# Last layer's inner norm moved from VectorE to GpSimd, with a new order of all steps

## Chip, cores and metric

The kernel runs on one core of a Trainium2 chip. The metric is the device time of one execution in microseconds (us), lower is better. PE is TensorE, DVE is VectorE, ACT is ScalarE, POOL is GpSimd, SP is the engine that only issues DMAs.

## What is computed

A decoder of two layers on x of 16 sequences x 128 positions x 128 features, in float32, with a layer norm after each of six blocks (mean and variance over the features, eps 1e-5, no weights). Cut to the blocks:

```python
x = ln(x + L0_attn(x))            # L: 16 heads of 8, content-to-position and position-to-content scores
x = ln(x + L0_xattn(x, ctx, ctx)) # R: retention against the context, decay matrix
x = ln(x + L0_ffn(x))             # F: gate/up/down, FP4 blocks of 16 quantised and dequantised
x = ln(x + L1_attn(x))            # A: causal, 64 heads of one feature
x = ln(x + L1_xattn(ctx, ctx, x)) # X: 16 heads, mask and window
x = ln(x + L1_ffn(x))             # M and E, below
# L1_ffn(x): a layer of its own inside
y = layernorm(x + mha(x), ln1_g, ln1_b)        # M: 16 heads
y = layernorm(y + moe(y), ln2_g, ln2_b)        # E: 8 experts, the chosen one per token; the inner norm
return y                                       # x + y goes through the last plain norm
```

The second of these two layernorms, with ln2_g and ln2_b, is the inner norm of this change. Its result is added to x, and the sum gets the final norm.

## The kernel before

The work is cut into steps. A step has an engine, a stage (one of the letters L, R, F, A, X, M, E, or setup), a kind ("xT", "qk", "oP", "ln") and an index, which is a sequence j (0 to 15), a pair p of sequences (0 to 7), or a finer number. `work()` (line 110) lists all steps with a planned duration in us, the steps they come after, and the buffers they take and hold (PSUM banks T, and rings in SBUF: `SLOTS`, line 59).

The class `Order` (line 390) makes the order. It computes for each step the longest way to the end and gives it a rank, `SKEW * pair + HASTE[stage] + EARLY[stage][pair] - way` (line 414). It then plays the planned durations through: at each moment, each free engine takes the ready step of lowest rank whose buffers are free. The result is one fixed list of steps for each engine, written out as one instruction stream each. At run time nothing is reordered: an engine that reaches a step whose input is not there waits, with all that is behind it. So the constants in lines 68 to 76 set where each step of the whole kernel stands.

Stage L runs first for all sequences, since its position scores fill a large SBUF area. When it is done the same area holds the weights and buffers of the other stages, and the eight pairs go through R, F, A, X, M, E one after another and overlapped. Two kinds of long blocks on DVE matter: the FP4 quantisers of F (steps "xq" and "hq", lines 1368 to 1381), and in A the split of the queries into three bf16 parts ("qs", lines 1609 to 1620). The queries' and keys' parts are written to DRAM (lines 825 and 832) and read back as rows (line 845, four DMAs for each of the two); the first causal dot of a pair (line 1089) waits for these rows. In the plan that whole step is ("SP", "A", "rows", p), 8.5 us.

The end of stage E for a sequence j runs like this. DVE step "y" (line 1687) takes the expert sum from PSUM, scales it, adds y and forms mean and variance (lines 1385 and 1386, the helper `statistics`). POOL step "root2" computes (variance + eps)^-0.5 with two small instructions (lines 1288 and 1289). DVE step "oP" of stage E (lines 1694 to 1701) waits for it, subtracts and scales (line 1389), multiplies with ln2_g (line 1698), adds ln2_b (1699), adds x (1700), and calls `statistics` again. POOL step "root" takes the root again and POOL step "ln" applies the final norm (line 1296). SP stores a pair when both are done (line 815). Two sequences at a time can be in this, since the ring RE has two slots.

Each dependent instruction on DVE and on POOL is followed by a wait for its own semaphore (`link`).

POOL's other steps are "root" and "ln" of every stage (M's "ln" has two more instructions, lines 1299 and 1300), "xb" (a bias added to x, line 1310), "ks" (split of the keys, lines 1318 to 1322) and "vz" (line 1337).

Of the kernel before, what the change touches and what calls it, by code (L numbers as in the profile page):

```python
# [6 lines left out]
ALU = mybir.AluOpType  # L7
ACT = mybir.ActivationFunctionType
# [56 lines left out]
WINDOW, BUSY = 3.413, 0.37  # L65
COUNTS = {"dots": 0.47, "apv": 1.5, "pv": 1.5, "tr": 0.9}

SKEW = 30
HASTE = [-103.3, -120.8, -39.5, -115.1, -788.6, -170.5, 319.2]
EARLY = [[-828.5, 188.8, -615.4, -58, -155.1, -129.9, -90.6, -121.8],  # L70
# [6 lines left out]


def columns(fields):
# [7 lines left out]
class Work:  # L87
# [5 lines left out]
    def add(self, eng, s, k, i, cost, *after, takes=()):  # L93
        node = (eng, s, k, i)
        assert node not in self.cost, node
        self.cost[node] = cost
        self.after[node] = list(after)
        self.takes[node] = list(takes)
        return node
# [10 lines left out]
def work():  # L110
    w = Work()
# [42 lines left out]
    pos = []  # L154
# [13 lines left out]
    def heads(s, p):  # L168
# [14 lines left out]
        for j in pair:  # L183
            o = j // OCT
            before = [q, k]
            if s == "L":
                before += [("ACT", "L", "pos", (o, 1, NC - 1, b)) for b in range(2)] + ([("DVE", "L", "kx", j - 1)] if j else [])
            if s == "X" and j > 1:
                before.append(("DVE", "X", "kx", j - 2))
            kx = add("DVE", s, "kx", j, 0.6, *before, takes=[("KX", (s, j))])  # L190
            until("KT", (s, p), kx)
            v = turn(s, "v", j, 0.23, 0.16, kx, *src, takes=[("V", (s, j))])
            if s == "X":
                add("DVE", "X", "cm", j, 0.2, masks[p], ("POOL", "L", "ln", OCT + 3), *([("DVE", "X", "pc", (n, b)) for n in (2 * j - 4, 2 * j - 3) for b in range(2)] if j > 1 else []))
            qk = add("PE", s, "qk", j, {"L": 3.05, "X": 1.06, "M": 1.06}[s], q, kx, *(first_score if s == "L" else []),
                     takes=[(x, (s, "qk", (2 * j + u, b))) for u in range(2) for b in range(2) for x in "TS"])
            until("KX", (s, j), qk)
            until("QT", (s, p), qk)
            for i in (2 * j, 2 * j + 1):
                for b in range(2):  # L200
                    a = add("DVE", s, "pc", (i, b), 0.62, qk, *([("DVE", "X", "cm", j)] if s == "X" else [])) if s in "LX" else qk
                    m = add("DVE", s, "qk", (i, b), 0.6, a)
                    e = add("ACT", s, "ex", (i, b), 1.17, m)
                    until("T", (s, "qk", (i, b)), a if s in "LX" else e)
                    t = add("PE", s, "tr", (i, b), 0.44, e, takes=[("T", (s, "tr", (i, b)))] + ([("ET", (s, i))] if b == 0 else []))
                    c = add("ACT", s, "tr", (i, b), 0.48, t)
                    until("T", (s, "tr", (i, b)), c)
                    until("S", (s, "qk", (i, b)), t)
                pv = add("PE", s, "pv", i, 0.47, *[("ACT", s, "tr", (i, b)) for b in range(2)], v,
                         takes=[("T", (s, "pv", i))] + ([("PT", (s, j))] if i % 2 == 0 else []))  # L210
                until("ET", (s, i), pv)
                oc = add("ACT", s, "pv", i, 0.16, pv)
                until("T", (s, "pv", i), oc)
            until("V", (s, j), pv)
            a = add("PE", s, "oN", j, 0.22, oc, ("ACT", s, "pv", i - 1), takes=[("T", (s, "oN", j)), ("O", (s, j))])
            until("PT", (s, j), a)
            n = add("DVE", s, "oN", j, 0.49, a)
            until("T", (s, "oN", j), n)
            if s != "M":
                biased[s, j] = [add("POOL", s, "xb", j, 0.5, ("PE", s, "xT", j), *biased[s])]  # L220
            out(s, j, 0.54 if s == "M" else 0.3, n, until_o=True)
# [37 lines left out]
    for p in range(NP):  # L259
# [38 lines left out]
        for j in pair:  # L298
# [6 lines left out]
        ks = add("POOL", "A", "ks", p, 3.3, d1)  # L305
        d2 = add("DVE", "A", "qs", p, 4.2, d1)
        kst = add("SP", "A", "kst", p, 1.7, ks)
        sent = add("SP", "A", "rows", p, 8.5, kst, d2, *([("PE", "A", "dots", 16 * (p - 1) - 1)] if p > 1 else []),
                   *([freed(4), freed(5)] if not p else []))
        v = turn("A", "v", p, 0.45, 0.16, *xT, a, *([("POOL", "A", "vz", p - 2)] if p > 1 else []))  # L310
        until("XT", ("A", p), ("PE", "A", "qkA", p), ("PE", "A", "v", p))
# [41 lines left out]
        for j in pair:  # L353
            a = add("PE", "E", "y", j, 3.85, *[("ACT", "E", "h", NF * p + f) for f in range(NF)], takes=[("T", ("E", "y", j)), ("RE", j)])
            d = add("DVE", "E", "y", j, 0.8, a, ("DVE", "E", "rt2", p))
            until("T", ("E", "y", j), d)
            r = add("POOL", "E", "root2", j, 0.85, d)
            d = add("DVE", "E", "oP", j, 1.8, r)
            r = add("POOL", "E", "root", j, 0.85, d)
            d = add("POOL", "E", "ln", j, 0.85, r)  # L360
            until("RE", j, d)
# [28 lines left out]
class Order:  # L390


    def __init__(self, w):
# [17 lines left out]
        rank = {}  # L411
        for n in w.cost:
            pair, at = pair_of(n), STAGES.find(n[1])
            rank[n] = SKEW * pair + (HASTE[at] + EARLY[at][int(pair)] if at >= 0 else 0.0) - way[n]
        self.steps = {e: [] for e in ("PE", "ACT", "DVE", "POOL", "SP", "DMA")}
        self.slot, self.turn, self.before = {}, {}, {}
        self.start, self.end = {}, {}
# [177 lines left out]
def build(nc, t):  # L595
# [3 lines left out]
    with ExitStack() as ctx:  # L599
# [134 lines left out]
        signal("least_ready", "DVE", *[(s, "qk") for s in ATTENTION])  # L734
        signal("probs_ready", "ACT", "ex")
        signal("biased", "POOL", "xb")
        signal("var_ready", "DVE", "oP", ("E", "y"))
        signal("rstd_ready", "POOL", "root", "root2")
        signal("cm_ready", "DVE", "cm")
# [526 lines left out]
        def _(pool):  # L1266
# [15 lines left out]
            def help_(s, k, i):  # L1282
# [7 lines left out]
                elif k == "ln":  # L1290
# [6 lines left out]
                    if s == "M":  # L1297
                        link(ins)
                        link(g.tensor_tensor(res, res, w("ln1g"), ALU.mult))
                        ins = g.tensor_tensor(X1[:, i, :], res, w("ln1b"), ALU.add)  # L1300
                    ins.then_inc(sigs["x_ready"].next(step), 1)
                elif k == "xb":

                    if s == "L":
# [39 lines left out]
        def _(dve):  # L1344
# [39 lines left out]
            def statistics(res, n, key):  # L1384
                link(v.bn_stats(st[:, n, 0:6], res))
                v.bn_aggr(st[:, n, 6:8], st[:, n, 0:6]).then_inc(sigs["var_ready"].next(key), 1)  # L1386

            def centre(dst, res, n):
                return v.tensor_scalar(dst, res, st[:, n, 6:7], st[:, n, 9:10], ALU.subtract, ALU.mult)

            def do(s, k, i):
                step = (s, k, i)
# [299 lines left out]
                else:  # L1692
                    n = SLOTS["RES"] + slot["RE", i]
                    res = RESE[:, slot["RE", i], :]
                    for due in sigs["rstd_ready"].due(dve, (s, "root2", i)):
                        dve.wait_ge(*due)
                    link(centre(res, res, n))
                    link(v.tensor_tensor(res, res, w("ln2g"), ALU.mult))
                    link(v.tensor_tensor(res, res, w("ln2b"), ALU.add))
                    link(v.tensor_tensor(res, res, X[:, i, :], ALU.add))  # L1700
                    statistics(res, n, step)
            scratch, done_hq, last_rt2, quantisers = [], [], [], []
            dve.wait_ge(loaded0, 16)
# [98 lines left out]
```

## Time and profile before

| | us |
|---|---|
| median of 3 runs | 954.12 |
| the three runs | 949.07, 954.12, 975.62 |
| the profiled execution | 951.12 |
| its span, first to last instruction | 949.3 |

The profile is of one execution. "Busy" of an engine is the time in which it had an instruction running. The granted clock is the share of full speed that TensorE was allowed; 1.00 is 2.4 GHz and 0.50 is 1.2 GHz, and values between are a mix over the stretch.

### The profile page before, as it was taken

Reading aid. Unit: us, or ns where it says so; the run is one execution under the profiler, and the core shown is the slowest. Engines: PE = TensorE matmul, PEld = TensorE weight load, DVE = VectorE, ACT = ScalarE, POOL = GpSimd, SP = SyncE. Lnnn points to the kernel's source line nnn. Section 1 sums busy time; section 2 is a strip of 40 time slices with the busy share of each in tenths; the row PEclk is TensorE's granted clock in tenths of the full one; section 3 lists DMA queues with packets and bytes.
Section 4 is the critical chain, followed back from the end, with each engine's and each line's share of the span. In section 5 each row is a group of like instructions: output and inputs, shape, how many; then the busy total and the mean of one; then the engine's idle time right before and its main releaser. Section 6 shows DMA issues by size and latency. Waiting matters only on the chain.

```text
span 949.3 us, 22721 instructions
## 1 busy us (share of the span) xinstructions
PE 841.2 (89%) x8633; PEld 611.6 (64%) x8633; DVE 661.4 (70%) x1659; ACT 685.9 (72%) x1949; POOL 260.9 (27%) x513
## 2 busy tenths in 40 slices
PE   7997988998886984898799899999988999989996
PEld 6996657996664643555467655574555567757875
DVE  5866746668799768767889967654796377774642
ACT  4666969667866653787777678798888988885842
POOL 0200100002154243243122546242224124133232
PEclk9999999999997896899799999999999999999999
DMA  3000000000200322020000202210001100000000
GB/s 116 1 1 1 2 1 2 1 1 1 78 24 9 57 83 52 8 47 1 8 1 6 48 6 56 48 44 8 2 7 29 21 1 2 7 8 1 7 7 11
DMA packets 27594, 19.37 MB, mean 20 GB/s; under 512 B 17344, under 2 KB 25664, under 8 KB 27232
## 3 DMA queue, kind: packets, MB, share of 16 engines
q1 hardware_dynamic: 27488, 17.93, 7.8%
q8 instruction: 70, 1.15, 0.5%
q14 instruction: 36, 0.29, 0.1%
HBM read 12.94 MB, written 5.18 MB: 19 GB/s over the span
## 4 chain that ended last, share of the span: by engine, by line
PE 52%; DVE 20%; ACT 19%; issue 4%; DMA 2%; SPq 2%; POOL 2%; POOLq 0%; DVEq 0%; ACTq 0%
PE ps_T L952 12%; ACT scores L1222 10%; PE ps_T L1144 5%; PE ps_T L979 4%; ACT scores L1246 4%; DVE least L1493 4%; PE ps_T L1111 4%; PE ps_T L988 4%; DVE scores L1484 4%; PE ps_T L971 4%; PE ps_T L1156 3%; ACT weightsT L1226 2%; PE ps_T L968 2%; PE ps_T L1089 2%; PE ps_T L1096 1%
## 5 line engine op out<-in xcount | busy, mean ns | idle before, releaser
L1288 POOL TENSOR_TENSOR statistics<-statistics,epsilon 128x1 f32<-128x1 f32 x128 | 25.8, 202 | 515.3 <-DVE statistics L1386 515.3
L1222 ACT ACTIVATE scores<-scores,least 128x128 f32<-128x128 f32 x512 | 154.0, 392 | 14.2 <-DVE least L1493 14.0
L979 PE MATMUL ps_T<-weights,scores 128*128 128x128 f32 x768 | 122.0, 299 | 33.9 <-ACT scores L1222 15.0
L1246 ACT ACTIVATE scores<-ps_T 128x512 f32<-128x512 f32 x256 | 134.8, 624 | 21.7 <-PE ps_T L1096 20.9
L979 PEld LDWEIGHTS ps_T<-weights,scores 128*128 128x128 f32 x768 | 92.2, 152 | 59.9 <-issue 23.6
L1226 ACT COPY weightsT<-ps_T 128x512 f32<-128x512 f32 x192 | 102.9, 613 | 12.9 <-PE ps_T L979 12.0
L1212 ACT COPY positions<-ps_T 128x512 f32<-128x512 f32 x128 | 74.6, 589 | 40.5 <-PE ps_T L952 40.5
L1484 DVE TENSOR_TENSOR scores<-ps_T,positions 128x512 f32<-128x512 f32 x128 | 79.7, 679 | 7.2 <-PE ps_T L971 7.1
L1144 PE MATMUL ps_T<-xT,positions 128*128 128x256 f32 x256 | 76.4, 396 | 2.5 <-ACT positions L1254 1.2
L1493 DVE TENSOR_REDUCE least<-scores 128x4 f32<-128x512 f32 x128 | 78.6, 674 | 0.0
L1289 POOL TENSOR_TENSOR statistics<-statistics,minus_half 128x1 f32<-128x1 f32 x128 | 73.0, 570 | 10.0
L1222 ACT ACTIVATE scores<-ps_T,least 128x128 f32<-128x128 f32 x256 | 69.6, 403 | 6.0 <-DVE least L1493 5.9
L1257 ACT ACTIVATE positions<-ps_T,positions 128x256 f32<-128x256 f32 x128 | 57.6, 484 | 20.2 <-PE ps_T L1148 16.9
L988 PE MATMUL ps_T<-weightsT,values 128*32 128x128 f32 x1536 | 65.4, 292 | 6.9 <-ACT weightsT L1226 3.7
L1111 PE MATMUL ps_T<-scores,queries_by_head 128*32 128x512 f32 x512 | 69.0, 611 | 1.1 <-ACT scores L1246 0.4
L1296 POOL TENSOR_SCALAR x<-residual,statistics 128x128 f32<-128x128 f32 x80 | 66.1, 829 | 5.6
L1459 DVE TENSOR_TENSOR k_by_head<-kT,weights 128x512 f32<-128x512 f32 x48 | 32.7, 703 | 49.1 <-PE ps_T L971 32.6
L952 PE MATMUL ps_T<-queries_by_head,pos_key 128*128 128x128 f32 x512 | 60.6, 280 | 0.7 <-DVE queries_by_head L1447 0.6
L952 PEld LDWEIGHTS ps_T<-queries_by_head,pos_key 128*128 128x128 f32 x512 | 59.5, 196 | 1.7 <-issue 1.6
L1156 PE MATMUL ps_T<-positions 128*128 128x128 f32 x512 | 59.8, 275 | 0.0
L988 PEld LDWEIGHTS ps_T<-weightsT,values 128*32 128x32 f32 x1536 | 39.1, 114 | 31.0 <-issue 18.1
L971 PE MATMUL ps_T<-k_by_head,qT 32*128 32x512 f32 x384 | 54.8, 639 | 4.2 <-DVE residual L1534 3.4
(223 smaller groups left out, 1670.8 us busy)
## 6 DMA issues: line engine op xcount, KB each, us to landing
positions<-k_rows SPq DMA_DIRECT2D x32, 72.0 KB
positions<-q_rows SPq DMA_DIRECT2D x32, 72.0 KB
positions<-in_experts SPq DMA_DIRECT2D x1, 2048.0 KB, 9.8
q_rows<-positions SPq DMA_DIRECT2D x8, 192.0 KB, 2.4
positions<-in_weights SPq DMA_DIRECT2D x1, 1271.5 KB, 6.8
x<-in_x SPq DMA_DIRECT2D x8, 128.0 KB, 4.6
positions<-in_mask SPq DMA_DIRECT2D x8, 128.0 KB, 2.2
positions<-in_ctx SPq DMA_DIRECT2D x8, 128.0 KB, 3.9
```

Source lines behind the costliest of these rows:

```text
L952: last = mm(o[n // 4][:, S * (n % 4):S * (n % 4) + S], lhsT=(PQ if m else PK)[:, S - 1 - q:2 * S - 1 - q], rhs=QE[:, c % 2, S * n:S * n + ...
L971: mm(o[r][:], lhsT=qT[32 * r:32 * r + 32, slot["QT", (s, p)], j % 2, :], rhs=KX[32 * r:32 * r + 32, slot["KX", (s, j)]].rearrange("p h k - ...
L979: last = pe.transpose(o[:, S * n:S * n + S], Sb[:, slot["S", (s, "qk", (i, b))], S * n:S * n + S], ident)
L988: last = mm(o[32 * quad:32 * quad + 32, 0:S], lhsT=V[:, slot["V", (s, j)], 32 * h:32 * h + 32], rhs=ET[:, slot["ET", (s, i)], S * n:S * n ...
L1111: last = mm(o[32 * strip:32 * strip + 32, :], lhsT=VZ[:, p % 2, j % 2, RG * strip + c // 4, :], rhs=Sb[:, slot["S", (s, "dots", (n, b))], ...
L1144: mm(o[:, 0:2 * S], lhsT=ew1[:, S * f:S * f + S], rhs=pairs(xT[:, slot["XT", (s, p)]]), start=True, stop=False, skip_group_check=True)
L1156: last = mm(o[:, 0:D], lhsT=HID[:, f, S * (i % 2):S * (i % 2) + S], rhs=ew2[:, D * f:D * f + D], start=False, stop=f == NF - 1)
L1222: ins = A(dst[:, S * x:S * x + S], src[:, S * x:S * x + S], ACT.Exp, scale=-1.0, bias=least[:, n, x:x + 1])
L1226: ins = nc.scalar.copy(ET[:, slot["ET", (s, i[0])], 512 * i[1]:512 * i[1] + 512], o[:])
L1246: ins = A(Sb[:, slot["S", step], :], o[:], ACT.Exp)
L1484: v.tensor_tensor(Sb[:, slot["S", use], :].rearrange("p (h k) -> p h k", h=4), T.tile(use)[:].rearrange("p (h k) -> p h k", h=4), x, ALU.a ...
L1493: v.tensor_reduce(least[:, n, :], scores.rearrange("p (h k) -> p h k", h=4), AX.X, ALU.min) \
```

## The change

Three edits. First, the four instructions of the inner norm (subtract and scale, times ln2_g, plus ln2_b, plus x) leave DVE step ("DVE", "E", "oP") and become a new POOL step ("POOL", "E", "af"), directly behind "root2". DVE's "oP" keeps only the statistics and waits for a new semaphore, `second_ready`. Second, three kinds of planned durations are changed: the rows step from 8.5 to 11.3 us, and the score matmuls "qk" of L from 3.05 to 2.95 and of X and M from 1.06 to 1.08. Third, the order constants are others: SKEW, HASTE and EARLY (64 numbers), and a new table KIND adds a number to the rank for each engine, stage and kind of step.

```diff
-SKEW = 30
-HASTE = [-103.3, -120.8, -39.5, -115.1, -788.6, -170.5, 319.2]
+SKEW = 36.2
+HASTE = [-47.7, -114, -251.5, -203.5, -1018.6, -328.3, 314.3]
...
+KIND = {('DMA', 'setup', 'w0'): -130.5, ('DMA', 'setup', 'w1'): 25.4, ('DMA', 'setup', 'raw'): -14.6, ('DMA', 'setup', 'x'): -73.5,
...
+        ('POOL', 'E', 'root2'): -9.9, ('POOL', 'E', 'af'): -6.5, ('DVE', 'E', 'oP'): -38.7, ('POOL', 'E', 'root'): -9,
+        ('POOL', 'E', 'ln'): -20.2}
...
-            qk = add("PE", s, "qk", j, {"L": 3.05, "X": 1.06, "M": 1.06}[s], q, kx, *(first_score if s == "L" else []),
+            qk = add("PE", s, "qk", j, {"L": 2.95, "X": 1.08, "M": 1.08}[s], q, kx, *(first_score if s == "L" else []),
...
-        sent = add("SP", "A", "rows", p, 8.5, kst, d2, *([("PE", "A", "dots", 16 * (p - 1) - 1)] if p > 1 else []),
+        sent = add("SP", "A", "rows", p, 11.3, kst, d2, *([("PE", "A", "dots", 16 * (p - 1) - 1)] if p > 1 else []),
...
             r = add("POOL", "E", "root2", j, 0.85, d)
-            d = add("DVE", "E", "oP", j, 1.8, r)
+            r = add("POOL", "E", "af", j, 2.3, r)
+            d = add("DVE", "E", "oP", j, 0.5, r)
...
-            rank[n] = SKEW * pair + (HASTE[at] + EARLY[at][int(pair)] if at >= 0 else 0.0) - way[n]
+            rank[n] = SKEW * pair + (HASTE[at] + EARLY[at][int(pair)] if at >= 0 else 0.0) + KIND.get(n[0:3], 0.0) - way[n]
...
+        signal("second_ready", "POOL", "af")
...
+                elif k == "af":
+                    g = nc.gpsimd
+                    n, res = SLOTS["RES"] + slot["RE", i], RESE[:, slot["RE", i], :]
+                    for due in sigs["rstd_ready"].due(pool, (s, "root2", i)):
+                        pool.wait_ge(*due)
+                    link(g.tensor_scalar(res, res, st[:, n, 6:7], st[:, n, 9:10], ALU.subtract, ALU.mult))
+                    link(g.tensor_tensor(res, res, w("ln2g"), ALU.mult))
+                    link(g.tensor_tensor(res, res, w("ln2b"), ALU.add))
+                    g.tensor_tensor(res, res, X[:, i, :], ALU.add).then_inc(sigs["second_ready"].next(step), 1)
...
-                    for due in sigs["rstd_ready"].due(dve, (s, "root2", i)):
-                        dve.wait_ge(*due)
-                    link(centre(res, res, n))
-                    link(v.tensor_tensor(res, res, w("ln2g"), ALU.mult))
-                    link(v.tensor_tensor(res, res, w("ln2b"), ALU.add))
-                    link(v.tensor_tensor(res, res, X[:, i, :], ALU.add))
+                    for due in sigs["second_ready"].due(dve, (s, "af", i)):
+                        dve.wait_ge(*due)
                     statistics(res, n, step)
```

The numbers of EARLY (seven rows of eight) are all replaced; the first row was -828.5, 188.8, -615.4, -58, ... and is -760.5, 164.3, -498.2, -19.2, ...

## Rows read from the trace of the kernel before

**Rows 1.** The page's head: span, and busy us of each engine.

```profile
span 949.3 us, 22721 instructions
...
PE 841.2 (89%) x8633; PEld 611.6 (64%) x8633; DVE 661.4 (70%) x1659; ACT 685.9 (72%) x1949; POOL 260.9 (27%) x513
```

**Rows 2.** The page's 40 slices: TensorE busy in tenths, and its granted clock.

```profile
PE   7997988998886984898799899999988999989996
...
PEclk9999999999997896899799999999999999999999
```

**Rows 3.** Busy us by stretch: start:end, length, engines, granted clock, DMA share, GB/s.

```profile
280.00:550.00 270.00, 224.34 (x2318) 146.36 (x2316) 219.22 (x576) 179.35 (x523) 94.21 (x178) 0.89 0.12 29
550.00:930.00 380.00, 355.39 (x3961) 239.83 (x3956) 240.70 (x715) 306.64 (x893) 126.05 (x252) 0.99 0.07 16
930.00:949.30 19.30, 9.90 (x80) 8.93 (x78) 5.06 (x18) 2.31 (x5) 4.54 (x10) 0.89 0.04 12
```

**Rows 4.** The same view of four short stretches.

```profile
280.00:310.00 30.00, 21.09 (x115) 15.00 (x114) 28.45 (x70) 16.11 (x53) 13.93 (x27) 0.78 0.09 22
350.00:390.00 40.00, 25.41 (x216) 16.55 (x216) 34.23 (x86) 17.91 (x55) 14.25 (x27) 0.74 0.16 35
440.00:460.00 20.00, 13.37 (x91) 7.92 (x83) 18.69 (x49) 13.65 (x43) 2.46 (x5) 0.67 0.03 8
530.00:550.00 20.00, 15.70 (x149) 10.12 (x148) 15.15 (x36) 8.70 (x24) 9.47 (x16) 0.83 0.21 35
```

**Rows 5.** TensorE's waits, 562 to 932 us: total, times, longest.

```profile
PE ps_T L979 <- DVE residual L1534: 3.5, 1, 3.5
...
PE ps_T L988 <- DVE positions L1513: 2.3, 1, 2.3
...
PE ps_T L912 <- POOL x L1296: 0.7, 2, 0.5
```

**Rows 6.** Groups by line on DVE and GpSimd: count, busy us, mean ns, idle before.

```profile
L1389 DVE TENSOR_SCALAR positions<-positions,statistics 128x128 f32<-128x128 f32 x16 | 5.6, 350 | 14.0 <-POOL statistics L1289 14.0
...
L1698 DVE TENSOR_TENSOR positions<-positions 128x128 f32<-128x128 f32 x16 | 4.7, 293 | 0.5
...
L1700 DVE TENSOR_TENSOR positions<-positions,x 128x128 f32<-128x128 f32 x16 | 4.7, 292 | 0.5
...
L1296 POOL TENSOR_SCALAR x<-positions,statistics 128x128 f32<-128x128 f32 x16 | 12.8, 798 | 1.6
...
L1300 POOL TENSOR_TENSOR positions<-residual,positions 128x128 f32<-128x128 f32 x16 | 7.6, 475 | 1.3
L1299 POOL TENSOR_TENSOR residual<-residual,positions 128x128 f32<-128x128 f32 x16 | 7.4, 460 | 1.3
```

**Rows 7.** Timeline of the end: start us, duration us, instruction, idle before.

```profile
937.08 3.74 PE L1156 MATMUL ps_T<-positions 128*128 128x128 f32 x32
...
940.86 0.35 DVE L1687 SCALAR_TENSOR_TENSOR positions<-ps_T,probability,positions 128x128 f32<-128x128 f32 x1
...
942.54 0.19 POOL L1288 TENSOR_TENSOR statistics<-statistics,epsilon 128x1 f32<-128x1 f32 x1
...
943.41 0.34 DVE L1389 TENSOR_SCALAR positions<-positions,statistics 128x128 f32<-128x128 f32 x1 [1.66 <-POOL statistics L1289]
...
946.28 0.80 POOL L1296 TENSOR_SCALAR x<-positions,statistics 128x128 f32<-128x128 f32 x1
```

**Rows 8.** Timeline of one row transfer, 358 to 372 us.

```profile
358.49 0.59 DVE L1620 CAST positions<-positions 128x256 bf16<-128x256 f32 x1
...
363.78 3.08 SPq L845 DMA_DIRECT2D positions<-q_rows  x4
...
371.37 0.61 PE L1089 MATMUL ps_T<-consts_bf 32*128 32x128 bf16 x8 [1.64 <-DMA positions<-q_rows]
```

**Rows 9.** TensorE's waits over the whole span, the one for the rows.

```profile
PE ps_T L1089 <- DMA positions<-q_rows: 5.2, 3, 3.0
```

**Rows 10.** Line 1296 on its own: duration in ns, minimum, median, maximum.

```profile
L1296 POOL TENSOR_SCALAR x<-residual,statistics x80: 786/797/1585, 110.1 to 837.9; 128x128 f32<-128x128 f32 x80
```

More of the change, by code:

```diff
@@ L66 @@
 COUNTS = {"dots": 0.47, "apv": 1.5, "pv": 1.5, "tr": 0.9}
-SKEW = 30
-HASTE = [-103.3, -120.8, -39.5, -115.1, -788.6, -170.5, 319.2]
-EARLY = [[-828.5, 188.8, -615.4, -58, -155.1, -129.9, -90.6, -121.8],
[6 rows of a table removed]
+SKEW = 36.2
+HASTE = [-47.7, -114, -251.5, -203.5, -1018.6, -328.3, 314.3]
+EARLY = [[-760.5, 164.3, -498.2, -19.2, -397.5, -125.9, -95.2, -167.7],
[6 rows of a table added]
+KIND = {('DMA', 'setup', 'w0'): -130.5, ('DMA', 'setup', 'w1'): 25.4, ('DMA', 'setup', 'raw'): -14.6, ('DMA', 'setup', 'x'): -73.5,
+        ('SP', 'setup', 'second'): 77.4, ('DMA', 'setup', 'second'): 33, ('SP', 'setup', 'experts'): 62.3, ('DMA', 'setup', 'experts'): 24.7,
+        ('DVE', 'setup', 'mb'): 90.3, ('PE', 'setup', 'bo'): 1.3, ('DVE', 'setup', 'bo'): 17.9, ('SP', 'R', 'ctx'): -99.1,
+        ('DMA', 'R', 'ctx'): -16.1, ('SP', 'X', 'mask'): -107.3, ('DMA', 'X', 'mask'): 110.7, ('SP', 'E', 'out'): -58.8,
+        ('DMA', 'E', 'out'): 25, ('PE', 'setup', 'rel'): -62.8, ('ACT', 'setup', 'rel'): -103.8, ('PE', 'setup', 'pos'): -4.7,
+        ('DVE', 'setup', 'pos'): 73.2, ('DVE', 'setup', 'wq'): -30, ('PE', 'setup', 'wT'): 23.1, ('ACT', 'setup', 'wT'): -48.9,
[37 rows of a table added]
 def columns(fields):
@@ L1386, in statistics @@
                 v.bn_aggr(st[:, n, 6:8], st[:, n, 0:6]).then_inc(sigs["var_ready"].next(key), 1)
-            def centre(dst, res, n):
-                return v.tensor_scalar(dst, res, st[:, n, 6:7], st[:, n, 9:10], ALU.subtract, ALU.mult)
             def do(s, k, i):
```

47 rows, old and new, of tables (EARLY, KIND) are left out of this document.

## Prediction, made before the changed kernel ran

> **What bounds the kernel now.** I read the page's head first. TensorE is busy for 841.2 of 949.3 us, DVE for 661.4, GpSimd for 260.9 [rows 1]. So TensorE is the resource that fills the span, and GpSimd has room. A total of 108 us (949.3 - 841.2) in which TensorE does nothing is what an order can win, and with it the time at the lower clock. The slices show where that is [rows 2]: TensorE's digits fall in slices 11 to 15 and again around 22, and the granted clock falls with them.
>
> Then the busy time by stretch [rows 3]. Between 280 and 550 us TensorE is busy 224.34 of 270 us at a mean granted clock of 0.89: 45.7 us idle, and (1 - 0.89) x 270 = 30 us given away to the lower level of 1.2 GHz. Between 550 and 930 us, where the last layer's experts run, it is busy 355.39 of 380 at 0.99: 24.6 us idle, 4 us of clock. The bound is thus not the same everywhere: the late stretch is TensorE's, at 94% busy; the middle one belongs to DVE.
>
> The four worst windows say so [rows 4]. DVE is busy 28.45 of 30, 34.23 of 40, 18.69 of 20 and 15.15 of 20 us in them, TensorE two thirds to three quarters. I price each as idle time plus (1 - clock) x length: 8.9 + 6.6 = 15.5 us; 14.6 + 10.4 = 25.0 us; 6.6 + 6.6 = 13.2 us; 4.3 + 3.4 = 7.7 us. That is 61 us in four places, 15.3 us on average. In each the granted clock fell while TensorE worked in small pieces behind DVE.
>
> **The change part by part.**
>
> *Inner norm off DVE.* Per sequence DVE loses one TENSOR_SCALAR of 350 ns and three TENSOR_TENSORs of 293, 293 and 292 ns, line 1699 being like line 1698 [rows 6]: 1.23 us, and 16 x 1.23 = 19.7 us in all. GpSimd gains a TENSOR_SCALAR of 798 ns and three TENSOR_TENSORs, which I take from the last layer's other norm on the same engine at 460 to 475 ns [rows 6]: 0.80 + 0.46 + 0.475 + 0.475 = 2.21 us, with three hand-overs of about 0.08 us (estimate from the step between the root's two instructions) 2.44 us; 16 x 2.44 = 39 us. GpSimd goes from 260.9 to about 300 us. No DMA moves with it.
>
> Where the saving falls: the first of these norms starts at 562 us, thus entirely in the late stretch and the tail, not in the middle one where DVE binds. There DVE is busy 240.70 of 380 us [rows 3]. TensorE's waits that DVE ended from 562 to 932 us are led by one of 3.5 us and one of 2.3 us [rows 5]; with the small ones they sum to 8.4 us. That is the upper bound of what a freer DVE can give without another order. None of the two large ones is behind an inner norm (a residual add, the combination of causal dots), and the removed work is 8% of DVE's in this stretch: I take -1 us. The other bound is that a norm of another stage queues behind the new block on GpSimd and TensorE waits for it. Behind it stand every later root and norm, the bias adds, and the key splits. TensorE now waits for GpSimd for 1.4 us in this stretch, 0.7 of it in [rows 5]. A block of 2.44 us takes 10% of the 380 us with all 16; were a third of the 16 in the way in full, that is 13 us. TensorE's queue there has experts' matmuls to do, so I take 0, and keep -8.4 and +13 for the range.
>
> *Tail.* Nothing hides this. The last expert matmuls are released at 940.82 us and from there one chain runs to the final norm's end at 947.08 [rows 7]. The inner norm on it takes DVE 1.36 us (943.41 to 944.77); on GpSimd 2.44: +1.1 us each. But there are two sequences, a and b, in that end, and GpSimd now serves both. Kept in today's sequence (root a, norm a, then b's root), a's statistics come 1.1 us late, b's root at about 944.1 instead of 942.54, and b's block adds 1.1: +2.7. With b's root and block put ahead of a's last norm: b's block ends at 945.1, then a's root and norm 1.65 us, b's 1.65 us: 948.6, +1.5. I take +2.
>
> The GPSIMD Engine Reference of the Trainium skill, § Engine selection, speaks against this part: elementwise work belongs on VectorE, and two-input operations are about twice as slow on GpSimd. The rows give 460 against 293 ns, a ratio of 1.6, so this trace agrees in direction and is milder in size. By the page's factor the block would be about 2 x 1.23 = 2.5 us, an estimate that lies beside the 2.44 from rows, and the sum stays.
>
> *Row transfers.* The planner gave the step from q's split to the first causal dot 8.5 us; it now gives it 11.3. In the trace the split's last cast ends at 359.09 us, the last row transfer's issue at 366.86, and the first dot runs at 371.37 [rows 8]: 12.3 us, so the new number is nearer the truth. TensorE's waits for these rows are 5.2 us over three [rows 9]. A plan that knows 2.8 us more of the delay saves at most 5.2 and costs nothing on the chip by itself; I take -3 (two of the three waits at half), bounds 0 and -5.2.
>
> *Order.* All 64 rank numbers change and each kind of step gets a rank of its own. This is the largest part and the trace cannot price it directly. Bounds: the middle stretch loses 45.7 + 30 = 76 us in 270, the late one 28.6 in 380, i.e. 7.5%; were the middle as good, it would lose 20, a gain of 56 us. The other bound is one more place like the worst of [rows 4], +25. What speaks for a gain is that the losses sit in few places in which DVE has one long block (two quantisers, two row splits) with nothing for TensorE planned beside it; rank per kind can separate exactly these. What speaks against: the planner's durations differ from the trace (the rows step just now by 3.8 us), so a plan that closes a gap may open another on the chip. I take one average place gone: -15.
>
> *Sum* against the profiled execution: 949.3 - 1 + 2 - 3 - 15 = 932.3 us of span. Around the span lie 951.12 - 949.30 = 1.8 us, and the median of the three runs is 954.12 - 951.12 = 3.0 us above the profiled one: 932.3 + 4.8 = 937.1, rounded to 937.
>
> **The rivals.**
>
> *The order brings nothing.* Gaps move but keep their sum, as TensorE and DVE each keep their work in the middle. For it: DVE is at 81% over all of 280 to 550 us [rows 3], so not much can be moved under it. Against it: the late stretch runs at 94%. Without the -15 and with the rows' wait kept: 949.3 - 1 + 2 = 950.3, +4.8 = 955 us.
>
> *More goes than one place.* The windows of 15.5 and 25.0 us both vanish, with the quantisers spread over work for TensorE: 949.3 - 40.5 - 1 + 2 - 3 + 4.8 = 912 us. For it: bounds allow 56. Against it: feed-forward's two quantisers in a pair still are some 10 us of DVE in one piece.
>
> *Slower: one more DVE-bound place.* The feed-forward's long quantiser of one pair comes to lie directly against the next row split, as at 350 to 390 us, at a place where today expert matmuls cover it. Then TensorE runs dry and its clock falls to 1.2 GHz. Price 25.0 us: 949.3 + 25 - 1 + 2 + 4.8 = 980 us. It decides for slower from 19 us on, so only a place nearly as long as the worst of today does it; one like 13.2 or 15.5 would not.
>
> *The block is held up on GpSimd.* Two engines share a way into SBUF, and the GpSimd block is stretched. The rows show some of it: the final norm's instruction takes 797 ns in the median, 1585 at most [rows 10], and 829 on average over 80, i.e. 32 ns each. 64 new instructions would cost 2 us of GpSimd in all, hidden; if all were at the maximum (+0.79 us each), 16 x 3.2 = 50 us of GpSimd, of which the tail shows 6 us: 943 us. SBUF — State Buffer of the Trainium skill, § SBUF: two separate sides, has this as an exclusive lock that a DVE operation with two SBUF inputs and a GpSimd one hold in turn; by the maximum that can happen, by the mean it is rare here.
>
> **How the numbers follow.** Forecast (one place gone, 922 to 944 us) 0.42, in it the GpSimd rival at 0.03; nothing gained (944 to 965) 0.28; more gone (under 922) 0.14; one more place (over 965) 0.16. The range leaves out about 0.06 below and 0.14 above: 916 to 968 us; the likeliest case alone is 922 to 944. 2% of 954.12, about what a measurement of this kernel can tell from no change, is 19 us: faster means under 935. That is all of the 0.14 and 0.26 of the forecast's 0.42, together 0.40. Slower means over 973: 0.13 of the 0.16. Within: 0.47.
>
> **What would show it.** DVE's busy time 19 to 20 us lower and GpSimd's 35 to 42 higher; the block at 2.3 to 2.6 us; the end from TensorE's last matmul to the last norm 1.5 to 2.7 us longer than 6.3; waits for the rows under 3 us; the mean clock above 0.955 and TensorE's idle time under 100 us, with the gain between 280 and 550 us. The forecast is wrong if the clock's low slices are as many as now, or if TensorE's waits after 562 us name GpSimd for more than some 5 us.

## The result, and the profile after it

The changed kernel takes 976.87 us in the median of three runs (972.56 to 977.53), against 954.12 us. The ratio is 1.024 with a 95% interval of 1.019 to 1.029. All of the interval lies above 1, so it is slower; whether by 2% or more isn't settled. Some executions of one kernel run at a lower mean clock and take longer, and the ratios compare the faster executions alone, so they are not exactly the quotients of the medians. The forecast was 937 us, and 976.87 lies above its range.

The head of the page after the change, with TensorE's busy tenths and its granted clock in 40 slices:

```profile
span 974.9 us, 22710 instructions
...
PE 857.0 (88%) x8633; PEld 616.5 (63%) x8633; DVE 646.9 (66%) x1595; ACT 687.8 (71%) x1949; POOL 295.2 (30%) x577
...
PE   7998999989767888899888988998899899988995
...
PEclk9999999999977988899989999998999989979998
```

Against [rows 1, 2] DVE has 14.5 us less to do (661.4 to 646.9) and GpSimd 34.3 us more (260.9 to 295.2): the move was made. But TensorE is busy 15.9 us longer (841.2 to 857.0) with the same 8633 matmuls, and idle 9.8 us longer (974.9 - 857.0 = 117.9 against 108.1). That makes the 25.6 us between the spans. The same matmuls in more busy time means more of them at 1.2 GHz, and the clock's row shows where: in the kernel before no slice after the 20th is below 0.9; now the 21st, 28th, 33rd, 36th and 40th are. Ten slices are below 0.9 where five were, which is one of the signs that the prediction had named for being wrong.

Busy time in the stretches of [rows 3]; the last row is the end, which is longer now:

```profile
280.00:550.00 270.00, 232.04 (x2466) 144.81 (x2466) 215.20 (x554) 185.96 (x528) 94.13 (x178) 0.90 0.12 28
550.00:930.00 380.00, 340.77 (x3636) 227.97 (x3637) 214.09 (x610) 288.58 (x847) 140.27 (x278) 0.96 0.07 16
930.00:974.90 44.90, 33.41 (x241) 27.97 (x239) 9.39 (x45) 15.45 (x36) 21.68 (x44) 0.92 0.02 7
```

The middle stretch improved, as was forecast, from 224.34 to 232.04 us of TensorE's time. The late one did the opposite: 355.39 us busy at 0.99 became 340.77 at 0.96, so 14.6 us more idle and about 11 us more lost to the clock (0.03 x 380). DVE is busy only 214 of these 380 us and ACT 289, so no engine is full in it.

Three short stretches of it:

```profile
660.00:680.00 20.00, 15.36 (x145) 9.45 (x137) 10.61 (x19) 16.99 (x49) 1.27 (x3) 0.83 0.02 7
780.00:810.00 30.00, 26.86 (x245) 17.53 (x245) 14.79 (x34) 27.66 (x86) 5.57 (x11) 0.84 0.14 26
850.00:880.00 30.00, 23.55 (x147) 13.86 (x139) 21.94 (x74) 18.59 (x59) 11.67 (x23) 0.83 0.02 5
```

DVE is busy 10.61 of 20 and 14.79 of 30 us in the first two. These are not DVE-bound places like those of [rows 4]. In the first ACT has 16.99 of 20 us, in the second 27.66 of 30; only the third has DVE in front with 21.94. Each engine in turn is the late one. TensorE's waits from 550 to 930 us (total, times, longest) say the same:

```profile
PE ps_T L1024 <- ACT scores L1267: 6.7, 16, 0.7
PE ps_T L1189 <- ACT weightsT L1271: 4.7, 3, 2.1
PE ps_T L1033 <- DVE scores L1535: 2.7, 1, 2.7
...
PE ps_T L957 <- POOL x L1341: 1.2, 3, 0.5
```

The longest wait is 2.7 us, where it was 3.5 us before [rows 5]. There are many of 0.4 to 2 us, and the largest total is transposes behind exponentials (6.7 us in 16, against 4.2 us in 9 before). In the whole list the waits that ACT ended sum to about 24 us, against about 12 us before, those that DVE ended to 13.1, against 8.4. GpSimd's share is 1.2 us. The stretch that had been packed well is packed worse.

### The profile page after: what moved, and what is told of

Read it like the earlier page. It is cut to its first block, busy times and chain, and to the rows that moved or that the text cites. A ratio compares the mean times of both kernels' runs of the same rounds, so it can differ in the third digit from the quotient of the medians.

```text
span 974.9 us, 22710 instructions
## 1 busy us (share of the span) xinstructions
PE 857.0 (88%) x8633; PEld 616.5 (63%) x8633; DVE 646.9 (66%) x1595; ACT 687.8 (71%) x1949; POOL 295.2 (30%) x577
## 4 chain that ended last, share of the span: by engine, by line
PE 59%; ACT 18%; DVE 16%; issue 3%; POOL 2%; DMA 1%; SPq 0%; POOLq 0%; DVEq 0%
PE ps_T L997 12%; ACT scores L1267 11%; PE ps_T L1201 5%; PE ps_T L1024 5%; PE ps_T L1156 5%; PE ps_T L1189 5%; PE ps_T L1033 4%; PE ps_T L1016 4%; DVE least L1544 4%; ACT weightsT L1271 3%; DVE scores L1535 3%; PE ps_T L1134 3%; PE ps_T L1013 2%; ACT scores L1291 2%; PE ps_T L1141 2%
## 5 line engine op out<-in xcount | busy, mean ns | idle before, releaser
L1267 ACT ACTIVATE scores<-scores,least 128x128 f32<-128x128 f32 x512 | 158.7, 397 | 12.7 <-DVE least L1544 12.0
L1291 ACT ACTIVATE scores<-ps_T 128x512 f32<-128x512 f32 x256 | 138.6, 620 | 22.1 <-PE ps_T L1141 22.0
L1024 PE MATMUL ps_T<-weights,scores 128*128 128x128 f32 x768 | 116.9, 288 | 39.2 <-ACT scores L1267 15.7
L1024 PEld LDWEIGHTS ps_T<-weights,scores 128*128 128x128 f32 x768 | 86.3, 145 | 69.6 <-issue 20.2
L1271 ACT COPY weightsT<-ps_T 128x512 f32<-128x512 f32 x192 | 105.8, 619 | 16.4 <-PE ps_T L1024 15.9
L1535 DVE TENSOR_TENSOR scores<-ps_T,positions 128x512 f32<-128x512 f32 x128 | 83.6, 681 | 11.7 <-PE ps_T L1016 11.6
L1189 PE MATMUL ps_T<-xT,positions 128*128 128x256 f32 x256 | 81.3, 415 | 9.9 <-ACT weightsT L1271 4.7
L1544 DVE TENSOR_REDUCE least<-scores 128x4 f32<-128x512 f32 x128 | 83.9, 681 | 2.1
L1189 PEld LDWEIGHTS ps_T<-xT,positions 128*128 128x128 f32 x256 | 41.1, 201 | 27.8 <-ACT weightsT L1271 5.9
L1201 PEld LDWEIGHTS ps_T<-positions 128*128 128x128 f32 x512 | 58.5, 192 | 0.0
```

The source lines that it names most:

```text
L1024: last = pe.transpose(o[:, S * n:S * n + S], Sb[:, slot["S", (s, "qk", (i, b))], S * n:S * n + S], ident)
L1189: mm(o[:, 0:2 * S], lhsT=ew1[:, S * f:S * f + S], rhs=pairs(xT[:, slot["XT", (s, p)]]), start=True, stop=False, skip_group_check=True)
L1201: last = mm(o[:, 0:D], lhsT=HID[:, f, S * (i % 2):S * (i % 2) + S], rhs=ew2[:, D * f:D * f + D], start=False, stop=f == NF - 1)
L1267: ins = A(dst[:, S * x:S * x + S], src[:, S * x:S * x + S], ACT.Exp, scale=-1.0, bias=least[:, n, x:x + 1])
L1271: ins = nc.scalar.copy(ET[:, slot["ET", (s, i[0])], 512 * i[1]:512 * i[1] + 512], o[:])
L1291: ins = A(Sb[:, slot["S", step], :], o[:], ACT.Exp)
```

## The move by itself, at its place

The block on GpSimd, as groups by line (mean ns), and the end of the kernel from the last expert matmuls on:

```profile
L1352 POOL TENSOR_SCALAR positions<-positions,statistics 128x128 f32<-128x128 f32 x16 | 13.3, 830 | 1.4
...
L1355 POOL TENSOR_TENSOR positions<-positions,x 128x128 f32<-128x128 f32 x16 | 7.6, 475 | 1.3
L1353 POOL TENSOR_TENSOR positions<-positions 128x128 f32<-128x128 f32 x16 | 7.3, 457 | 1.3
L1354 POOL TENSOR_TENSOR positions<-positions 128x128 f32<-128x128 f32 x16 | 7.3, 455 | 1.2
```

```profile
961.15 3.74 PE L1201 MATMUL ps_T<-positions 128*128 128x128 f32 x32
...
966.83 0.80 POOL L1352 TENSOR_SCALAR positions<-positions,statistics 128x128 f32<-128x128 f32 x1
...
968.77 0.45 POOL L1355 TENSOR_TENSOR positions<-positions,x 128x128 f32<-128x128 f32 x1
...
971.81 0.80 POOL L1341 TENSOR_SCALAR x<-positions,statistics 128x128 f32<-128x128 f32 x1
```

The block takes 830 + 457 + 455 + 475 = 2217 ns, 2.39 us with its hand-overs (966.83 to 969.22 us); forecast were 2.21 and 2.44. From the last matmul's end (961.15 + 3.74 = 964.89) to the last norm's end (972.61) it is 7.72 us, against 6.26 us before [rows 7]: +1.5 us, the lower of the two values that were worked out.

### First pair: order and place, crossed

The first kernel keeps the old order and moves only the norm; the second keeps the new order and moves only the norm back. Both do it on the finished lists of steps, so that nothing is planned anew.

```diff
 # first: the kernel before, after its order is made
+    steps["POOL"] = [y for x in steps["POOL"] for y in ([x, ("E", "af", x[2])] if x[1] == "root2" else [x])]
 # and the "af" code and the wait of DVE's "oP" as in the change
 # second: the changed kernel
+    steps["POOL"] = [x for x in steps["POOL"] if x[1] != "af"]
 # and the four instructions in DVE's "oP" as before
```

> The move alone: the order of the kernel before is kept step for step, and only the inner norm's four instructions stand on GpSimd, directly behind their root. Theory O (the new order is the loss): the late stretch keeps its waits, the end grows by the 1.5 to 2.7 us of the longer block, so the time is 0 to +5 us against before. Theory M (the move is the loss, through steps held up behind the block on GpSimd and DVE waiting in place for it): most of the 23 us is here, thus +15 us or more.

> The order alone: the changed kernel's order is kept step for step, and only the inner norm's four instructions are back on DVE, at the place of its statistics step. Theory O: within 5 us of the changed kernel, that is 970 to 978 us. Theory M: back near 955 us.

| | norm on DVE | norm on GpSimd |
|---|---|---|
| old order | 1 (before) | 1.012 (1.004 to 1.020) |
| new order | 1.025 (1.018 to 1.032) | 1.024 (1.019 to 1.029) |

The new order costs its 2.4% with the norm at either place; the median of the second kernel is 980.97 us. So the order is the loss, and theory O holds in the new order. In the old order the first kernel lies between the two theories. It is about 1.2% slower, some 12 us, against 0 to +5 for O and +15 or more for M; the medians are 966.96 and 958.31 us. What is new there is DVE's wait in place for the block (total us, times, longest):

```profile
DVE statistics L1396 <- POOL positions L1312: 45.9, 12, 4.7
```

In the kernel before DVE waited 14.0 us at that place [rows 6]; now it is 45.9 us in as many waits. (In the new order, with the norm on GpSimd, it is 14.9 us in 7.) The instructions taken off DVE are worth 19.7 us and the added wait is 31.9. In the last part some of it reaches TensorE. From 780 us on there is a wait of it here that is not in the list of the kernel before for that part:

```profile
PE ps_T L1005 <- DVE heads_out L1511: 2.2, 3, 1.3
```

It is the transpose of the head outputs, behind DVE's head sums, which stand in DVE's list behind the waiting statistics step.

### Moving the waiting step away

If DVE's wait is the cost, DVE should do something else first.

```diff
+    for x in [x for x in steps["DVE"] if x[0:2] == ("E", "oP")]:
+        at = steps["DVE"].index(x)
+        room = 0
+        while room < 3 and at + 1 + room < len(steps["DVE"]) and steps["DVE"][at + 1 + room][0] != "E":
+            room += 1
+        steps["DVE"].remove(x)
+        steps["DVE"].insert(at + room, x)
```

> The first experiment (old order, inner norm on GpSimd) with DVE's statistics step put up to three steps later in DVE's list, where no step of stage E stands in between (seven of the sixteen move). If DVE's waiting in place for the block, with head sums and other work behind it, is what the move costs, DVE's wait there falls from 45.9 us by a third or more and the time by 2 to 5 us. If the cost is the longer way through GpSimd itself, the time stays or grows by 1 to 3 us.

The edit as written moves six of the sixteen steps, each by three places, and not seven.

```profile
DVE statistics L1403 <- POOL positions L1319: 29.5, 8, 4.4
```

```profile
PE ps_T L921 <- POOL positions L1309: 2.2, 1, 2.2
```

DVE's wait fell by a third, from 45.9 to 29.5 us, and the time did not fall: 975.60 us, ratio to before 1.023 (1.013 to 1.034), which is a larger loss than either reading had said. The interval overlaps that of the first kernel (1.004 to 1.020), so that it is slower than that one isn't shown. TensorE's wait behind the head sums after 780 us went from 2.2 us to 0.5 us, and one of 2.2 us behind M's norm on GpSimd (line 1309 of this kernel) has come in its place. Statistics come later on DVE, root and norm later on GpSimd, and M's norm stands behind them there. So the theory that DVE's standing in place is the cost falls in this form.

What the 1.2% is made of stays open. That a longer E chain is in the way of something, on whichever engine it is made to stand, is a reading and isn't shown. The spans of the kernel before and of the first kernel differ by 12.9 us, but the first kernel's matmuls are already some 4 us late at 550 us, before the first moved norm runs and while both kernels do the same work. That part can't come from the move.

## Why the new order is slower: what the plan says

The kernel contains its planner, and the planner gives an end time of its own, from its planned durations. It is a number of the program, not of the chip. Two more edits test whether it means anything.

```diff
 # third: the kernel before
-        sent = add("SP", "A", "rows", p, 8.5, kst, d2, ...
+        sent = add("SP", "A", "rows", p, 11.3, kst, d2, ...
 # fourth: the changed kernel
-            rank[n] = SKEW * pair + (...) + KIND.get(n[0:3], 0.0) - way[n]
+            rank[n] = SKEW * pair + (...) - way[n]
```

> The kernel before with one number changed: the planner's duration of the row transfers 11.3 instead of 8.5 us. Constants of the rank stay, the plan is played anew. Played through with its own durations the plan then ends at 952.2 us instead of 907.5. Theory P (a plan's own end says what the chip will do, and rank constants only fit the durations that they were found with): some 40 us slower than before, 985 to 1000 us. Rival Q (a plan with truer durations is better on the chip whatever its own end): equal or faster than before.

> The changed kernel without the table KIND in the rank, all else as changed; the plan's own end is 970.8 us against 927.9 with the table. Theory P: some 40 us slower than the changed kernel, 1005 to 1025 us. Rival Q: no clear relation, anywhere from 960 to 990 us.

The two heads, the third kernel first (span, busy us, granted clock by slice):

```profile
span 996.9 us, 22718 instructions
...
PE 859.7 (86%) x8633; PEld 625.1 (63%) x8633; DVE 660.4 (66%) x1659; ACT 692.7 (69%) x1949; POOL 261.1 (26%) x513
...
PEclk9999999999968577997999798999898999999999
```

```profile
span 1013.1 us, 22704 instructions
...
PE 868.1 (86%) x8633; PEld 623.8 (62%) x8633; DVE 638.6 (63%) x1595; ACT 690.7 (68%) x1949; POOL 298.9 (30%) x577
...
PEclk9999999999978587798998998989999999999998
```

999.18 us (ratio 1.044, 1.038 to 1.050) and 1016.38 us (1.062, 1.055 to 1.069), both in the range that theory P gave. One planned duration, nearer the truth than before, makes the kernel 4% slower.

The 2.8 us themselves are not the price. With 8.4 or 8.6 us in place of 8.5, the plan of the kernel before ends at 944.2 or 939.9 us instead of 907.5 (played through only, not run on the chip). Ten other values from 8.3 to 11.3 us all give an end between 936 and 992 us. So the rank constants fit the durations that they stand with, and each step away from those that was tried costs the plan 28 us or more.

The changed kernel's plan ends at 927.9 us, that of before at 907.5: it was 20 us longer before anything ran. It also has the loss in the place where the chip has it. In the plan TensorE's idle time between 520 and 885 us goes from 40.3 to 57.0 us, where the traces have 24.6 and 39.2 us between 550 and 930 us.

### A last bit

With the change's own constants and costs, one line of the planner's clock model can be written with one rounding instead of two:

```diff
-            left = (n + 1) * WINDOW - at
+            left = float((n + 1) * Fraction(WINDOW) - Fraction(at))
```

The exact product and difference are rounded once, as a fused multiply-add does. At 446.07 us of the plan ACT becomes free. With two roundings this is at 446.0707500000008, a last bit before the exponential of the second bank of unit 7 is ready (446.0707500000009), and ACT takes the copy of a transpose of unit 6 first. With one rounding both moments are 446.07075000000106, and the exponential goes first. All later choices follow, and the plan ends at 896.7 us instead of 927.9.

> The changed kernel, constants and costs untouched; only the planner's line that computes what is left of a clock window rounds once instead of twice, a difference in the last bit. It flips ties between steps that are ready at the same moment, and the plan played through ends at 896.7 us instead of 927.9. Theory P (the chip takes the plan's own end plus 45 to 49 us, as the first four kernels did): 942 to 946 us, faster than before and 31 us faster than the changed kernel. Rival R (the constants' order is bad for the chip in ways that the plan does not see, rows or clock): 965 us or more.

```profile
span 938.1 us, 22703 instructions
...
PE 841.8 (90%) x8633; PEld 609.9 (65%) x8633; DVE 645.7 (69%) x1595; ACT 688.2 (73%) x1949; POOL 299.7 (32%) x577
...
PE   7998999998957798799899889999799999999995
...
PEclk9999999999977897899999999999999999999998
```

The two stretches, as in [rows 3]:

```profile
280.00:550.00 270.00, 234.67 (x2652) 143.38 (x2653) 204.39 (x540) 195.92 (x549) 98.45 (x187) 0.91 0.14 32
550.00:930.00 380.00, 355.69 (x3691) 250.52 (x3688) 232.19 (x667) 294.18 (x862) 156.80 (x301) 0.99 0.06 13
```

940.84 us, ratio to before 0.989 (0.980 to 0.998): 36 us faster than the changed kernel, from the last bit of one line, and just under the 942 to 946 of theory P. The middle stretch is better than before (234.67 against 224.34 us) and the late one is as good (355.69 at 0.99). It shows that the move, the rows' duration and the constants were not slow in themselves; the order that the constants gave in this kernel was. The time is near the forecast for the change, 937 us, but that confirms nothing of the forecast, which knew nothing of this tie.

Whether the constants had been found with a planner that rounds so is a guess that nothing here can confirm, but they fit that plan much better than their own. The plan of 896.7 us is as narrow a point as that of the kernel before: with one rounding and rows at 11.25 or 11.35 us instead of 11.3 it ends at 932.2 or 941.2 us (again played through only). The 927.9 us of the changed kernel are what such constants give one step beside their point.

### Orders found anew

A search over all rank constants (SKEW, HASTE, EARLY, KIND), with the plan's end as its measure and equal time for each, gave three more orders. The edits replace only the constants; the second and third also have the norm on DVE, and the third the old durations.

```diff
-SKEW = 36.2
-HASTE = [-47.7, -114, -251.5, -203.5, -1018.6, -328.3, 314.3]
+SKEW = 129.4
+HASTE = [-2435.5, -1153.9, 186.4, -854.0, -2398.8, -2297.3, 3555.1]
...
```

> The changed kernel with the order constants found anew by a search over all of them with the planner's own end as the measure; inner norm on GpSimd, all durations as in the change. Plan's end 870.0 us. Theory P: 915 to 919 us, thus the fastest of all. Rival: below some 890 us the plan's small gaps are filled by work that the chip cannot keep in time, and it lands at 930 us or more.

> The same search, as long, with the inner norm on DVE as before and the changed kernel's other durations. Plan's end 885.3 us. Theory P: 930 to 934 us, faster than before without the move. With the other searched kernel it shows how much an order is worth at either place of the norm.

> The same search with the durations of the kernel before (rows 8.5 us) and the norm on DVE. Plan's end 891.3 us. The two searched orders with rows at 11.3 us came in 59 and 71 us above their plans. If the rows' truer duration makes a plan more honest, this one lies further above its plan than those, thus 955 us or more. If what a search wins below about 900 us is lost to the chip in any case, it lies 50 to 70 us above: 941 to 961 us. Theory P as first stated (45 to 49 us above): 936 to 940 us.

Heads of the first and the second:

```profile
span 925.8 us, 22709 instructions
...
PE 840.2 (91%) x8633; PEld 608.1 (66%) x8633; DVE 644.8 (70%) x1595; ACT 684.1 (74%) x1949; POOL 293.4 (32%) x577
...
PE   6998999998976689988899989999999999999995
...
PEclk9999999999989797899999999999999959999998
```

```profile
span 955.4 us, 22692 instructions
...
PE 855.9 (90%) x8633; PEld 620.3 (65%) x8633; DVE 665.2 (70%) x1659; ACT 685.7 (72%) x1949; POOL 263.6 (28%) x513
...
PE   6998989998976599889889889999999899999996
...
PEclk9999999999997765989967899999999999999999
```

The first takes 929.26 us, ratio to before 0.977 (0.968 to 0.986), the lowest median of all. It is faster than before by about 2.3%. It missed theory P (915 to 919 us) and lies at the edge of its rival (930 or more). The second is at 956.73 us, ratio 1.005 (1.000 to 1.010), no better than before for a plan 22 us shorter; theory P had 930 to 934 us. The four runs of the third are 941.31, 958.44, 959.38 and 974.78 us. That is too wide for a ratio, so it doesn't tell whether the rows' truer duration helps.

All eight plans beside the spans of the profiled executions, in us:

| kernel | plan's end | span | difference |
|---|---|---|---|
| before | 907.5 | 949.3 | 41.8 |
| changed | 927.9 | 974.9 | 47.0 |
| before, rows at 11.3 | 952.2 | 996.9 | 44.7 |
| changed, no KIND | 970.8 | 1013.1 | 42.3 |
| changed, one rounding | 896.7 | 938.1 | 41.4 |
| searched, norm on GpSimd | 870.0 | 925.8 | 55.8 |
| searched, norm on DVE, rows at 11.3 | 885.3 | 955.4 | 70.1 |
| searched, norm on DVE, rows at 8.5 | 891.3 | 957.6 | 66.3 |

The first five lie within 6 us of each other, over plans 74 us apart. The first two that were searched here against the plan alone lie 12 and 27 us beyond the mean of those five, 43.4 us. For the third this isn't settled: its profiled execution lies 23 us beyond the mean, its shortest run has a span of 939.5 us, a difference of 48.2, only 5 us beyond.

The page of the second shows its surplus as clock: granted 0.5 to 0.7 of full speed in slices 13 to 16. The plan has TensorE busy for 761.0 us there and the trace for 855.9, which is 94.9 us more; for the first five kernels it is 66 to 79 us more. In the first searched kernel it is 77.3 us (762.9 planned, 840.2 in the trace), so there the surplus is not in the clock alone. That a hard search uses what the planner has wrong is what these two suggest; for the clock, one of them shows it.

### What the move is worth in a good order

```diff
 # the kernel with one rounding, and the first searched one, each with its order kept
+    steps["POOL"] = [x for x in steps["POOL"] if x[1] != "af"]
 # and the norm's instructions back on DVE
```

> The kernel with the one changed rounding, its order kept step for step, with only the inner norm back on DVE in place. It measures the move inside the best order that was made for it. If the move pays where the order was made for it (DVE freed of 19 us, block covered), this is 3 to 8 us slower than the 940.8 us with the norm on GpSimd. If the move is worth nothing by itself there, it is within 3 us of that.

> The searched order for GpSimd (929.3 us) kept step for step, with the inner norm back on DVE in place. Same two readings: 3 to 8 us slower if the move pays in an order made for it, within 3 us if not.

With the norm back on DVE the ratios to before are 0.993 (0.988 to 0.997) and 0.976 (0.972 to 0.981), against 0.989 (0.980 to 0.998) and 0.977 (0.968 to 0.986) on GpSimd. In both pairs the intervals overlap. The medians, 951.56 against 940.84 and 934.23 against 929.26 us, lean to GpSimd by 11 and 5 us, but they are from separate sets of runs, and by the ratios nothing is shown.

The traces of the first pair say what part of the 11 us may be. TensorE's matmuls start within 1 us of each other up to 600 us, and at 700 us those with the norm on DVE are 12 us late. In between that execution has the granted clock at 0.5 to 0.8 in its slices 29 to 31. The same 24 us in both (columns as in [rows 3]), norm on GpSimd first:

```profile
692.00:716.00 24.00, 23.87 (x301) 14.52 (x294) 9.70 (x24) 20.36 (x54) 9.65 (x17) 1.00 0.15 26
```

```profile
692.00:716.00 24.00, 24.00 (x221) 10.67 (x213) 6.88 (x19) 12.43 (x27) 6.21 (x11) 0.50 0.13 25
```

TensorE is busy all the time in both, at 2.4 GHz in one and at 1.2 GHz in the other. Much of the 11 us can be such a course of the clock. So in an order made for it no cost of the move is seen; that it gains isn't shown either.

## Why the prediction was wrong, step by step

- *What bounds the kernel.* Right for the late stretch: TensorE. For the middle one it is right in part. The four windows are DVE's, but over the whole stretch DVE and TensorE are busy alike (219.22 and 224.34 us [rows 3]), and no run here took work off DVE there. TensorE's lowest slices in that stretch are the 13th, 16th and 20th [rows 2], and not "11 to 15 and again around 22". The price of a window counts idle time at the low clock twice, once as idle and once as clock, so it is too high. The middle stretch did gain 7.7 us of TensorE's time.
- *Inner norm off DVE.* The sizes held: 2.22 us of instructions per block against 2.21, 35.5 us in all. With the order kept, DVE's busy time falls by 19.4 us in the old order (661.4 to 642.0) and by 18.5 in the new one (665.4 to 646.9), against the forecast 19.7. That the changed kernel shows only 14.5 comes from the new order, which by itself raises DVE's busy time by 4 us (661.4 to 665.4). The operations did not become longer: the score sums have a mean of 679 and 681 ns. Records that overlap are counted once, and fewer of them overlap in the new order. That the saving is worth about 1 us of time is neither confirmed nor refuted: in three of four orders the two places of the norm can't be told apart. In the old order the move cost 1.2%, some 12 us, near the +13 that was kept as the bound. I had put it at a third of the blocks being in another norm's way on GpSimd; the first experiment's trace shows first of all DVE waiting for the block, and that the two numbers are near is luck as far as is known.
- *Tail.* +1.5 us against +2, in the second of the two sequences that were worked out.
- *Row transfers.* The wait of TensorE for the rows went away: none is in the list of its waits now. The transfer itself is hardly shorter: 11.9 us from the last cast's end to the first dot (12.3 before, [rows 8]), of which 8.1 are up to the end of the issues (7.8 before); the planner has come nearer to it:

```profile
348.04 0.29 DVE L1671 CAST positions<-positions 128x256 bf16<-128x256 f32 x1
...
353.03 3.36 SPq L890 DMA_DIRECT2D positions<-q_rows  x4
...
360.25 0.61 PE L1134 MATMUL ps_T<-consts_bf 32*128 32x128 bf16 x8
```

  It was booked as -3 us and as nothing else. Under the constants of the kernel before that one number is worth +44.7 us in the plan and +4.4% on the chip, since it changes the order of everything. The step "costs nothing on the chip by itself" is the second that failed.
- *Order.* This is the step that failed: "I take one average place gone: -15". It was +23 to 25 us. Its other bound, "+25", was about the size, but with another mechanism: not one more DVE-bound place, but a whole stretch packed less well, 14.6 us more idle in many short waits, most of them ended by ACT, and a granted clock of 0.96 for 0.99. The reason is that the constants do not fit the planner that this kernel has: its own plan ends 20 us later than that of before, and one tie decided the other way makes the kernel 36 us faster. I priced the order from gaps that could be closed and took the late stretch as given. Nothing in the trace held it as given: it was good only because of the order, and all of the order was replaced. A stretch at 94% had more to lose than to win.
- *Rivals.* The slower one had 0.16 and was thought to need a place like the worst of [rows 4]; the time came out on its side, but not by its mechanism. The rival of a block held up on GpSimd played little part: the block's first instruction has a mean of 830 ns and a median of 797, 0.03 us each, and 1304 ns at most. The exclusive lock in SBUF — State Buffer of the Trainium skill, § SBUF: two separate sides, would allow for that longest one; no run here shows what held it.
- *Two-input operations.* They took 455 to 475 ns against 292 or 293 on DVE [rows 6], a ratio of 1.6. This is in the direction of GPSIMD Engine Reference of the Trainium skill, § Engine selection, and milder than its factor of about two. It did not decide: with the norm at either place the new order takes the same time.

## What to carry to other kernels

Where a list scheduler writes the order, a change of one planned duration or of a rank constant is a change of the whole program. Its price is not in the changed operation, and not only in the gaps that it might close; the well-packed stretches are at stake too. Play the plan through before believing in it: here its own end told the differences between five kernels within 6 us. Play it also with a duration a little off: where the end jumps by 30 us, the constants fit one point, and a tie or a truer number throws them off it. And a plan's end is only worth chasing as far as its clock and durations are true; beyond that, each candidate has to be measured.

## What was not expected of the hardware

- Two kernels that do the same work in the same order do not keep the same time. Up to 550 us, before the first moved norm runs, TensorE's matmuls start within 1 us of each other in the pair with one rounding, within 3.2 us in the new order, within 4.2 us in the old one and within 8.1 us in the searched one.
- The late stretch lost 15 us more of TensorE's time to waits, none of them over 2.7 us in the list, and its granted clock went from 0.99 to 0.96, with slices at 0.7 and 0.8. That the short waits made the clock fall isn't shown. The kernel with one rounding has 355.69 us busy at 0.99 in this stretch; the same order with the norm on DVE has 355.85 at 0.94, so the clock was lower there with no more idle time. From 692 to 716 us it is at 0.50 with TensorE busy in all 24.00 us.
- A block of 2.4 us put between two steps of one chain made DVE wait 31.9 us longer over 12 waits in an order not made for it, which is more than the 19.7 us of work that it was spared. In the new order DVE waits there for 14.9 us in all.
